# Local attention: which engine multiplies by the cosines, and when the norms are computed

**Profiler page.** How to read it: one execution, slowest core, us unless ns; L and a number is a source line. 1 busy time by engine, 2 the same in 40 slices (tenths; PEclk the granted TensorE clock), 3 DMA queues, 4 the chain that set the end, 5 groups by cost and what they waited for, 6 DMA issues and landing times. The chain is left out here.

```text
span 4066.4 us, 100338 instructions
## 1 busy us (share of the span) xinstructions
PE 3269.7 (80%) x35658; PEld 2056.8 (51%) x35677; DVE 2891.4 (71%) x7309; ACT 1931.8 (48%) x3774; POOL 1705.4 (42%) x1604
## 2 busy tenths in 40 slices
PE   6688888888367578888886888888887888888878
PEld 5445454454245344444443655555544555555644
DVE  6777677675434467777775888888645888888757
ACT  4445555554033246666664555555423455555422
POOL 1233333331435433333233656565423666565534
PEclk9889999999588889999998999999988999999989
DMA  2300000000012200000000010101011100101011
GB/s 80 102 29 6 6 6 6 6 4 1 29 49 69 70 13 7 5 6 5 6 2 21 22 26 21 26 21 25 14 42 28 27 22 21 26 21 26 18 36 48
DMA packets 171519, 101.57 MB, mean 25 GB/s; under 512 B 81306, under 2 KB 154572, under 8 KB 171340
## 3 DMA queue, kind: packets, MB, share of 16 engines
q1 hardware_dynamic: 167244, 91.02, 8.7%
q0 software_dynamic: 4096, 8.40, 0.7%
HBM read 34.23 MB, written 20.45 MB: 13 GB/s over the span
## 5 line engine op out<-in xcount | busy, mean ns | idle before, releaser
L2275 POOL TENSOR_TENSOR win_swapped<-win_raw,win_w_sin 128x512 f32<-128x512 f32 x256 | 380.1, 1506 | 467.5 <-ACT win_raw L2195 467.5
L1996 PE MATMUL win_bank<-win_w_w_qkv,win_h_t 128*128 128x512 f32 x768 | 393.5, 636 | 3.6 <-ACT win_h_t L2188 2.0
L908 DVE TENSOR_REDUCE mha_neg_top<-mha_ps_s 128x2 f32<-128x512 f32 x512 | 341.4, 685 | 62.9 <-PE mha_ps_s L517 59.3
L717 ACT ACTIVATE mha_probs<-mha_ps_st 128x512 f32<-128x512 f32 x512 | 293.3, 600 | 180.9 <-PE mha_ps_st L523 180.9
L717 ACT ACTIVATE gqa_probs<-gqa_ps_st 128x384 f32<-128x384 f32 x512 | 251.5, 491 | 258.6 <-PE gqa_ps_st L532 255.7
L2287 POOL TENSOR_TENSOR win_turned<-win_turned,win_swapped 128x1024 f32<-128x1024 f32 x128 | 352.6, 2755 | 21.4 <-issue 10.6
L2320 DVE TENSOR_TENSOR win_scaled<-win_turned,win_inv_norm 128x1024 f32<-128x1024 f32 x128 | 289.2, 2259 | 23.2 <-issue 22.9
L2195 ACT COPY win_raw<-win_bank 128x512 f32<-128x512 f32 x256 | 149.5, 585 | 189.9 <-PE win_bank L1996 177.7
L2266 DVE TENSOR_TENSOR win_turned<-win_raw,win_w_cos 128x1024 f32<-128x1024 f32 x64 | 200.0, 3126 | 37.0 <-ACT win_raw L2195 27.1
L905 DVE TENSOR_REDUCE gqa_neg_top<-gqa_ps_s 128x1 f32<-128x128 f32 x512 | 146.4, 286 | 103.6 <-PE gqa_ps_s L528 93.5
L906 DVE TENSOR_REDUCE gqa_neg_top<-gqa_ps_s 128x1 f32<-128x256 f32 x512 | 211.6, 413 | 0.1
(11 more groups left out here) (352 smaller groups left out, 9632.7 us busy)
## 6 DMA issues: line engine op xcount, KB each, us to landing
win_v_ext<-win_v_ext SPq DMA_DIRECT2D x64, 260.0 KB, 3.4
win_v_ext<-win_v_ext SPq DMA_DIRECT2D x64, 130.0 KB, 3.3
moe_rows_in<-in_const_zeros SPq DMA_DIRECT2D x20, 256.0 KB
moe_xs<-moe_rows_in SPq DMA_DIRECT2D x20, 256.0 KB, 3.0
moe_rows_out<-moe_y SPq DMA_DIRECT2D x20, 256.0 KB
sha_x_in<-in_x SPq DMA_DIRECT2D x32, 128.0 KB, 2.2
net_x_res<-in_x SPq DMA_DIRECT2D x32, 128.0 KB, 2.2
gqa_x_in<-net_x_res SPq DMA_DIRECT2D x32, 128.0 KB, 2.0
```

Source lines behind the costliest of these rows:

```text
L717: act.activation(probs[:, (u ^ 1) % 8, 0:n_cols], ps_st[u % 2][:, 0:n_cols], ACT.Exp, scale=scale)\
L908: last = dve.tensor_reduce(neg_top[:, :, h:h + 1], ps_s[h % 2][:, :].rearrange("p (t c) -> p t c", t=TILES), AX_X, ALU.max, negate=True)
L1996: pe.matmul(bank[t][:, :], h_t[:, t * P:(t + 1) * P], w_qkv[:, c, :], start=True, stop=True).then_inc(sem[done], 1)
L2275: pool.tensor_tensor(b[:, :, :, a:a + LD // 2], x[:, :, :, other:other + LD // 2], sin[c][:, :, a:a + LD // 2].unsqueeze(2).broadcast_to(h ...
```

**Old kernel.**

| what | value |
|---|---|
| time, median of 3 runs | 4067.61 us (4066.99 to 4078.36) |
| the profiled execution, its own time | 4068.39 us |
| its span in the profile | 4066.4 us |
| busy: TensorE (PE) | 3269.7 us, 80% |
| busy: VectorE (DVE) | 2891.4 us, 71% |
| busy: ScalarE (ACT) | 1931.8 us, 48% |
| busy: GpSimd (POOL) | 1705.4 us, 42% |
| granted TensorE clock, mean | 0.93 of full speed |

**Reference program.**

```python
h = shift_token(x)
q, k, v = jnp.split(h @ wqkv, 3, axis=-1)      # 8 heads of 64
q = l2norm(q) * qs
k = l2norm(k) * ksc
# rotary_xpos
q = q * cos * scale + rotate_half(q) * sin * scale
k = k * cos / scale + rotate_half(k) * sin / scale
o = local_attention(q, k, v)                   # softmax in windows of 64 keys and the 64 before
x = x + o @ wo
```

**Change tried.** Both cosine products are done on VectorE, q's and k's, one after the other. GpSimd does the sine products of a tensor as soon as the raw tensor is there, and adds when the cosine product is there; it no longer waits for the scaling of q. The norms (twelve small instructions on VectorE) move from the end of a step, between the two halves of the maxima, to the next step, between the split of the maxima and the first `scale`.

```diff
             def rotate(s, c):
                 pool.wait_ge(sem["qk"[c] + "_raw"], s.n * 2 + 2)
                 times_sin(c)
-                if c == 0:
-                    wait_count(pool, sem["q_ready"], s.n)
-                    times_cos(pool, 0)
                 pool.drain()
-                if c == 1:
-                    pool.wait_ge(sem["k_cos_ready"], s.n + 1)
+                pool.wait_ge(sem["qk"[c] + "_cos_ready"], s.n + 1)
                 pool.tensor_tensor(turned[c][:, :, :], turned[c][:, :, :], swapped[c][:, :, :], ALU.add)\
                     .then_inc(sem["qk"[c] + "_rotated"], 1)
...
-            def turn_k(s):
-                dve.drain()
-                dve.wait_ge(sem["k_raw"], s.n * 2 + 2)
-                times_cos(dve, 1).then_inc(sem["k_cos_ready"], 1)
+            def turn(s, c):
+                dve.drain()
+                dve.wait_ge(sem["qk"[c] + "_raw"], s.n * 2 + 2)
+                times_cos(dve, c).then_inc(sem["qk"[c] + "_cos_ready"], 1)
...
                 if do_scores:
+                    norms(s)
                     scale(s, 0)
                     scale(s, 1)
                 if front:
-                    turn_k(s + 1)
+                    turn(s + 1, 0)
+                    turn(s + 1, 1)
                 if finish:
                     residual(s - 2)
...
                 if do_scores:
                     maximum(s, 0)
-                if front:
-                    norms(s + 1)
```

More of the change, by code:

```diff
@@ L1941, in windowed_attention @@
         names = ("zeroed ht_done ht_copied q_done k_done v_done q_raw k_raw v_taken q_squared k_squared "
-                 "k_cos_ready q_rotated k_rotated q_ready k_ready qt_done qt_copied kt_done kt_copied "
+                 "q_cos_ready k_cos_ready q_rotated k_rotated q_ready k_ready qt_done qt_copied kt_done kt_copied "
                  "s_done max_done m_rows_ready mt_done mt_copied st_done exp_done o_done norm_done "
```

**Forecast.** The prediction took VectorE's chain from the second maximum to the residual as the bound: 15.4 us against 13.8, 1.6 us more in each of 64 steps, about 100 us, giving 4165 us, likely between 4090 and 4205.

**Effect.** Slower: a run takes 3.3% more time than it did.

| | before | after |
|---|---|---|
| time, median | 4067.3 us (4065.88 to 4078.36, 4 runs) | 4204.37 us (4201.43 to 4209.47, 4 runs) |
| span of the profiled execution | 4066.4 us | 4202.3 us |
| busy: VectorE (DVE) | 2891.4 us, 71% | 2865.8 us, 68% |
| busy: GpSimd (POOL) | 1705.4 us, 42% | 1505.8 us, 36% |
| granted TensorE clock, mean | 0.93 | 0.908 |

The ratio is 1.0332, with a 95% interval from 1.0312 to 1.0353: 137 us slower. Both engines that the change touches are less busy than before, and the kernel is slower all the same. So the time went into waits, and they are found in one step of the local attention.

The account below looks back on a forecast made before the run.

Parts of the forecast that it names:

- the chain on VectorE sets the pace: In each step, VectorE's work from second maximum to residual sets the pace; residual 13.78 us after TensorE's last scores before the change.
- the norms are the loss: Norms, 2.9 us, move behind the split: maximum starts some 1.7 us earlier, but norms end at 2645.5, ahead of both scalings.
- GpSimd's sines hold the norms up: Behind the split: some 0.7 us of norms precede the sines, which block until 2643.34; the remaining 2.2 us follow.
- GpSimd's add gets in ahead of k's cosine product: After q's cosine: GpSimd's add of q holds VectorE about 2.3 us, so k's cosine ends at 2653.2, the residual at 2653.6.
- The size of the chain: From TensorE's last scores to the residual: 15.4 us against 13.8, so 1.6 us more in each of 64 steps.
- With the rest of the step behind the residual as before: TensorE's turns of q and all else after the residual were taken as unchanged, adding nothing to the 1.6 us a step.

**Why the prediction was nearly right about the chain and wrong about the rest of the step.**

The forecast was slower, 4165 us between 4090 and 4205; the time is 4204.37 us, against 4067.3 us before. Two things make the loss: the move of the norms lengthens the chain on VectorE (some 63 of the 137 us), and most of the longer waits that follow from it lower TensorE's clock (74 us). That the time lies inside the range, 0.6 us under its upper end, is luck, as the sum had no term for the clock: with the chain at its measured size, 64 times 1.1 us, it would have come to about 4137 us.

- **That the chain on VectorE sets the pace** held. The prediction followed the work from TensorE's last scores through maximum, split, norms, scalings and cosine products to the residual, for which TensorE waits before it turns q. TensorE's wait there is 3.2 to 3.5 us in most steps of the changed kernel, and no other wait of a step is near it.
- **That the norms are the loss** held, and is the main cause. With the norms alone put back and both cosine products left on VectorE, the kernel took 4033.67 us: their new place costs 171 us, the lower clock included. With the norms alone moved and q's cosine product left on GpSimd it took 4237.98 us. At the end of a step they had filled a time in which VectorE waited for TensorE's next scores anyway, and had held the maximum up by 1.7 us; behind the split all of them lie on the chain.
- **That GpSimd's sines hold the norms up** held. Two of the twelve norm instructions take 1.10 and 1.15 us instead of 0.19 us. With the sines of q cut from 128x1024 elements to 128x64 in every sequence but the first, the norms take 2.9 us instead of 4.8 and the kernel 4017.17 us in one run. SBUF — State Buffer, section "SBUF: two separate sides", in the Trainium skill, says that a VectorE instruction with two inputs in SBUF and a GpSimd instruction that reads SBUF exclude each other for a whole instruction, the one that starts first ahead. By that rule a tiny instruction can wait as long as a large one, and this trace agrees: 1.15 us for 128x32 elements, beside a sine product of 1.26 us. But the sines are not a new cost. In the kernel before, the split of the maxima waited for them instead: its two instructions took 0.77 and 1.14 us, and 0.18 us each in the changed kernel. Against the kernel with the norms put back, the chain from the last scores to the residual is 1.6 us longer (14.87 against 13.25 us). By the rows, 2.9 us of norms come onto it and 1.7 us of delay of the maximum leave it, while the waits for the sines only change from 1.6 to 1.9 us. What the norms cost where the sines are short at either place was not run.
- **That GpSimd's add gets in ahead of k's cosine product** held: the pair of cosine products takes 4.74 us. But this is no loss against the old order, in which k's scaling and k's cosine product each waited for GpSimd (3.35 and 3.14 us): the move of q's cosine product alone brought 36 us.
- **The size of the chain** was somewhat too large: 15.4 us from the scores to the residual were estimated and 14.87 were measured, against 13.78 before. The norms were put at 5.4 us, as though none of them could run between the start of the first sine product and the end of the second; one got through between the two and the next ended with the second (2637.84 and 2637.79), and they took 4.8 us. So a step at full clock became 1.1 us longer, not 1.6.
- **"With the rest of the step behind the residual as before"** is the step that failed. TensorE stood still for 3.2 to 3.5 us ahead of that rest, in most steps its granted clock fell to 0.50, and it went on at that clock: eight turns of q took 1.94 us instead of 1.06, and the way from there to the end of the last scores 10.03 us instead of 8.94. With twelve products that nobody reads keeping TensorE busy in the wait, the clock stayed at 1.00 and the kernel took 4130.74 us. So 74 of the 137 us are the clock and some 63 us the chain itself. The forecast had 100 us for the chain and nothing for the clock, and the two errors partly cancel. TensorE: Matmul & The Clock Gate, section "HAM oscillation — how this bites in real kernels", in the Trainium skill, tells of idle gaps, waits for DMA there, after which the next burst of matmuls begins at half the clock, again in every turn of a loop. The trace shows that (a granted clock of 0.50) after most of these waits for the residual, though not after all.

Why the clock falls after one wait of 3.2 us and not after another of 3.5 us was not tried.

**What to carry to other kernels.**

Before an instruction is moved, ask what its engine did at the old place: at the old place, where VectorE waited for TensorE, the norms held the chain up by 1.7 of their 2.9 us, and at the new one by all of their 4.8 us. Small instructions are not cheap beside another engine that excludes them: a norm instruction of 0.19 us took 1.10 or 1.15 us where it waited for a large one. And a chain that makes TensorE stand still costs more than the wait where the clock falls in it; such a wait is worth pricing by the timeline behind it, not by its own length alone.

**What the runs showed of the hardware that was not expected.**

A granted clock of 0.50 appeared behind waits of about 3.2 to 3.5 us, where the waits of the kernel before, 0.8 to 0.9 us in most steps, had left it near 1.00 (1.00 and 1.00 in the two stretches of 100 us against 0.91 and 0.91). Twelve products of 128x512 whose results nobody reads (eleven of them are recorded, in 2.54 us) held it at 1.00 and were worth 74 us. And the two engines' exclusion goes instruction by instruction: between GpSimd's two sine products one norm instruction gets through (it ends at 2636.62, the second sine product starts at 2636.53), and the next one waits for the second (1.10 us, then 1.15 us), while the ones behind them take 0.19 us again.
